# Two clears moved ahead of a weight split, and one value product issued earlier

**Profiler page.** How to read it: one execution, slowest core, us unless ns; L and a number is a source line. 1 busy time by engine, 2 the same in 40 slices (tenths; PEclk the granted TensorE clock), 3 DMA queues, 4 the chain that set the end, 5 groups by cost and what they waited for, 6 DMA issues and landing times.

```text
span 369.4 us, 7518 instructions; the slowest of 8 cores (365.6 to 369.4 us)
## 1 busy us (share of the span) xinstructions
PE 328.1 (89%) x2677; PEld 190.4 (52%) x2677; DVE 276.6 (75%) x646; ACT 268.0 (73%) x789; POOL 247.2 (67%) x283
## 2 busy tenths in 40 slices
PE   4986899899989977899999998899999999997855
PEld 4873566566656654799333343434354444353334
DVE  2695877877687753575899778798889888988671
ACT  1344776678667665207746499999999999999981
POOL 3281687557544647305999605689988998899982
PEclk9998999999999999899999999999999999999988
DMA  5250020322403011103000000000000000000000
GB/s 154 104 116 2 2 44 25 61 38 47 84 2 55 3 32 28 30 2 85 1 2 0 0 0 4 0 0 18 0 14 2 15 1 16 1 15 2 15 1 28
DMA packets 7241, 9.68 MB, mean 26 GB/s; under 512 B 1306, under 2 KB 4516, under 8 KB 7204
## 3 DMA queue, kind: packets, MB, share of 16 engines
q1 hardware_dynamic: 6256, 8.66, 10.3%
q10 hardware_dynamic: 948, 0.55, 0.5%
HBM read 3.69 MB, written 1.06 MB: 13 GB/s over the span
## 4 chain that ended last, share of the span: by engine, by line
PE 46%; ACT 30%; DVE 17%; issue 3%; DMA 2%; SPq 1%; POOL 1%
ACT junk L1255 13%; ACT z_ring L1267 8%; PE ps L420 5%; PE ps L698 5%; PE ps L422 4%; PE ps L421 4%; PE ps L599 4%; PE ps L427 4%; DVE z_ring L1069 3%; PE ps L583 2%; PE ps L569 2%; ACT big L1152 2%; PE ps L547 2%; PE ps L766 2%; DVE big L892 2%
## 5 line engine op out<-in xcount | busy, mean ns | idle before, releaser
L1409 POOL TENSOR_TENSOR acc<-z_ring,acc 128x512 f32<-128x512 f32 x69 | 87.9, 1274 | 15.2 <-ACT z_ring L1267 8.2
L1069 DVE SCALAR_TENSOR_TENSOR z_ring<-ps,ssq,rows_bc 128x256 f32<-128x256 f32 x208 | 86.3, 478 | 1.8
L1255 ACT ACTIVATE junk<-ps 128x256 f16<-128x256 f32 x208 | 81.1, 467 | 0.8 <-PE ps L756 0.5
L1267 ACT ACTIVATE z_ring<-z_ring 128x1024 f32<-128x1024 f32 x52 | 59.9, 1158 | 1.1 <-DVE z_ring L1069 1.1
L1255 ACT ACTIVATION_READ_ACCUMULATOR junk<-ps 128x1 f32 x208 | 58.1, 292 | 0.0
L1341 POOL TENSOR_TENSOR big<-big,rz 128x512 f32<-128x512 f32 (+1 forms) x28 | 26.2, 936 | 43.2 <-DVE rz L907 43.0
L753 PE MATMUL ps<-big,ot 128*128 128x512 f16 x104 | 39.5, 380 | 7.4 <-DVE z_ring L1069 7.4
L1392 POOL TENSOR_TENSOR z_ring<-w_taps,feat 128x512 f32<-128x512 f32 x20 | 27.5, 1398 | 19.1 <-ACT feat L1189 19.1
L754 PE MATMUL ps<-big,ot 128*128 128x512 f16 x104 | 39.4, 379 | 0.0
L901 DVE TENSOR_TENSOR big<-ps,big 128x256 f16<-128x256 f32 (+1 forms) x28 | 10.9, 390 | 29.0 <-ACT big L1159 29.0
L1152 ACT ACTIVATE big<-ps 64x512 f32<-64x512 f32 x49 | 28.6, 584 | 2.3 <-PE ps L569 2.0
(11 more groups left out here) (207 smaller groups left out, 847.5 us busy)
## 6 DMA issues: line engine op xcount, KB each, us to landing
z_ring<-z_ring SPq DMA_DIRECT2D x6, 256.0 KB, 3.7
res_even<-z_ring SPq DMA_DIRECT2D x4, 256.0 KB, 4.0
out<-out_sb SPq DMA_DIRECT2D x8, 128.0 KB, 2.1
feat<-in_w_qkv SPq DMA_DIRECT2D x1, 768.0 KB, 8.4
w_taps<-taps_apart SPq DMA_DIRECT2D x12, 64.0 KB, 3.2
res_odd<-z_ring SPq DMA_DIRECT2D x3, 256.0 KB, 4.2
x_pix<-in_x SPq DMA_DIRECT2D x4, 128.0 KB, 5.4
x_pix<-in_x ACTq DMA_DIRECT2D x4, 128.0 KB, 5.0
```

Source lines behind the costliest of these rows:

```text
L1069: last = V.scalar_tensor_tensor(z_ring[:, slot, u, at], ps[:, pair_bank(2 * p + u), at], ssq[:, slot, 2, n:n + 1], rows_bc[:, 0, :], ALU.m ...
L1255: last = A(junk[:, g % 4 * 2 + o, :], ps[:, pair_bank(g), o * C:(o + 1) * C], ACT.Square, accum_out=ssq[:, g // 2 % ZR, 0, n:n + 1])
L1267: A(z, z, ACT.Prelu, alpha=NEG_SLOPE).then_inc(S["l_ready"], 1)
L1409: G.tensor_tensor(acc[:, u, :], *terms, ALU.add).then_inc(S["l_added"], 1)
```

**Starting point.**

| what | value |
|---|---|
| time, median of 3 runs | 371.06 us (371.02 to 371.23) |
| profiled execution, span of its slowest core | 369.4 us |
| spans of the 8 cores | 365.6 to 369.4 us |
| PE busy | 328.1 us (89%) |
| DVE busy | 276.6 us (75%) |
| ACT busy | 268.0 us (73%) |
| POOL busy | 247.2 us (67%) |
| chain that ended last, by engine | PE 46%, ACT 30%, DVE 17%, issue 3%, DMA 2% |

**Reference program.**

```python
x = x + L0(gn(x), w_qkv, w_out, b_out, rel_h, rel_w)
x = x + L1(gn(x), W, conv_w, conv_b, ln_gamma, ln_beta)

# L0: attention in windows of 8x8 pixels, stride 4: 7x7 overlapping windows
qkv = einsum('bnwlc,oc->bnwlo', windows, w_qkv)        # 8 heads of 32
dots = q @ k.T * scale + (bias_h + bias_w)[..., None]
out = softmax(dots) @ v
res[window pixels] += out @ w_out.T + b_out            # windows are added up

# L1: per pixel and image row the most similar pixel of that row is looked up,
# then a convolution of 7 taps along the rows, LayerNorm, leaky ReLU, mean
A = norm @ diag(W) @ norm.T
top = feat[argmax(A over the columns of each row)]
y = conv7(top) + conv_b
out = mean(leaky_relu(layernorm(y) * ln_gamma + ln_beta))
```

**Modification.** In PE's order the value products of step 0 are issued in step 0, between its scores and the first quarter of the next band's projection, and not in step 1 after that step's quarter. All other steps stay as they are. In GpSimd's program the two clears stand ahead of the wait for the normalisation's coefficients (`gn_coef`) and the split of the weights, behind a wait for `su_max_taken`, which DVE signals early in setup. They stood after the split.

```diff
@@ PE, the loop over the steps t = (band b, step s) @@
-                if b + 1 < BANDS:
+                if b + 1 < BANDS and t:
                     project(b + 1, s, use)
-                if 1 <= t <= ALL_STEPS:
-                    project_values(t - 1)
+                if t == 0 or 2 <= t <= ALL_STEPS:
+                    project_values(max(t - 1, 0))
                 if 2 <= t < ALL_STEPS + 2:
                     turn_probs(t - 2)
+                if t == 0:
+                    project(1, 0, use)
                 if 3 <= t < ALL_STEPS + 3:
                     sums(t - 3)
@@ GpSimd, setup @@
             own(G.memset(bias_map[:], 0.0))
+            pool.wait_ge(S["su_max_taken"], 1)
+
+            G.memset(w_taps[:], 0.0).then_inc(S["su_taps_cleared"], 1)
+            G.memset(res_odd[:], 0.0).then_inc(S["res_cleared"], 1)
 
             pool.wait_ge(S["gn_coef"], 1)
             pool.wait_ge(S["w_in_loaded"], 16)
...
             G.tensor_copy(earlier[:], earlier_in)
-
-            G.memset(w_taps[:], 0.0).then_inc(S["su_taps_cleared"], 1)
-            G.memset(res_odd[:], 0.0).then_inc(S["res_cleared"], 1)
```

**After the run.** The kernel needs nearly the same time, 0.22% less.

The changed kernel takes 370.28 us (median of 11 runs) against 371.06 us before, ratio 0.9978 with a 95% interval of 0.9969 to 0.9987: a gain of 0.8 us, where 2.1 us were forecast. The profiled execution has a span of 368.4 us on its slowest core (core 4), against 369.4 us (core 2) before.

What follows compares the result with a forecast made beforehand. Between 22 and 46 us no engine's throughput was taken to bound, but the handovers among PE, ACT and DVE, with DVE last. 1.6 + 0.5 = 2.1 us off 371.1 gave 369.0 us, range 367.5 to 370.3.

Steps and rivals of the forecast that it cites:

- the hold that was to be removed: DVE's fourteen-element operation at 22.86 us takes 3.30 us, read as held by GpSimd's two clears until 26.1 us.
- 0.5 us of clock: Clock term at the next band's projection, 32.99 us: 1.1 us at an even chance, counted as 0.5 us.
- About 1.6 us off the chain: With the clears at about 6 us, DVE keeps up with ACT and PE's product group at 27.50 us needn't wait.
- What is saved here should reach the end: Between 22 and 46 us the last engine sets the attention's start, then PE is nearly always busy; savings carry through.
- If the clock then stays up, another 1.1 us; an even chance: Projection at 32.99 us: idle before it shortened to about 2.9 us; six products then save 0.18 us each.
- The rivals that were named: Ways to a slower kernel: later low clock from PE's idle, or DVE's statistics held; near 372.2 us, chance slower 0.06.
- DVE's statistics at 9.5 us: Rival in setup: the moved clears hold these statistics and the gain is eaten; near 372.2 us, chance slower 0.06.
- low pieces did come later on more cores: Rival: the low clock comes later, in the stretch PE bounds; near 372.2 us, chance slower 0.06.
- PE's longer idle time in the next step: Same rival's reason: PE's idle in the next step grows by 0.66 us, the value products' time; chance slower 0.06.

**Why the prediction was half right.**

The direction was right, and so was the hold that was to be removed; the size was not: 2.1 us forecast, 0.8 measured. The forecast added 1.6 us at the start of the attention and 0.5 us of clock. Measured were 1.46 us, nothing, and 0.7 us lost on the way to the end.

- **Main cause of the measured gain.** Two clears of GpSimd, 1.8 us each, held back DVE's small tensor_scalar operations: fourteen elements took 3.30 us and ended as the second clear did. Moved to 6.3 us, ahead of the weights' split, they hold nothing, and the fourteen elements take 0.22 us. With the clears moved alone the kernel took 370.42 us against 371.01 before; with the value products moved alone 371.04. With the clears left in place and the three DVE operations written with a second tensor input it took 370.36 us. Right as predicted.
- **"About 1.6 us off the chain."** Measured from the coefficients' signal to the first scores: 13.16 us before on every core, 11.46 after on two cores, and up to 12.09 on the others, which now wait for the second staging DMA of the first band's tokens. That is 1.70 us less, and 1.46 on average. The term was nearly right; the DMA, which the forecast didn't look at, had been hidden behind the wait for DVE and takes 0.24 us of it. Why it lands late on some cores stays open.
- **"What is saved here should reach the end."** This step failed, and it is the main cause of the small gain: it put the clock's answer to an earlier start at nothing. Behind the first scores the cores of the profiled executions lose 1.0 us on average, in stretches whose work is unchanged, by the granted clock. It is low (1.2 GHz for 2.4) in some pieces: on all cores between 30 and 38 us, on some near 150 us and near the end, and near 72 us on 2 of 8 cores after the change (1.7 us each) and on none before. Over all executions the clock withheld from a core (its span times the missing share of the clock) is 4.42 us before and 5.66 after, and by how core spans go with it within one kernel, 0.7 us for each us, that costs about 0.9 us, an estimate. That this takes the rest of the gain is borne out by a pair in which idle products keep PE busy ahead of the first low piece, so that it is gone on all 16 cores: the kernel before with them takes 370.81 us and the changed one 369.10, 1.8 us apart after allowing for their runs of before, where the plain pair is 0.8 us apart; in that pair the clock withheld falls, from 4.20 to 3.27 us. The low piece near 72 us goes with the earlier start: without idle products it is on 13 of 32 cores in four kernels whose first scores come 11.5 to 12.1 us after the coefficients' signal, and on none of 16 in two where they come at 13.16. Why an earlier start brings it there is not shown. It is not a fixed toll either: in the kernel before, the filling took 0.9 us out of one stretch and the later pieces gave all of it back.
- **"If the clock then stays up, another 1.1 us; an even chance."** The size was right for the changed kernel, which got 1.2 us faster with the idle time filled; the kernel before gained 0.1 us by the same filling. The chance was too high: shortening the idle time from 3.56 to 2.80 us by the value products kept the clock up on none of 8 cores in the changed kernel, on 1 of 8 in the same kernel with the later staging DMAs held back, and on 2 of 8 with the value products moved alone. The 0.5 us came to nothing.
- **The rivals that were named.** DVE's statistics at 9.5 us were not held (1.30 us for two, as before), and low pieces did come later on more cores, which was named as a way to a slower kernel. They ate part of the gain and not all: of the 1.46 us, 0.8 are left in the median. Whether PE's longer idle time in the next step (1.32 us for 0.79), which the forecast named as the reason, had a part in it is doubtful: the piece near 72 us came as well, on 3 of 8 cores, with the clears moved alone, and there that idle time is 0.3 to 0.4 us.

The Trainium skill, page TensorE: Matmul & The Clock Gate, section "What's actually happening", says that the gate has two states, 1.2 and 2.4 GHz, and that where the clock changes varies from run to run of one kernel. The traces agree: core 4 had a mean granted clock of 0.977 in one execution of the changed kernel and 0.994 in another. Cores of one execution differ too, in where the clock falls, and their spans lie between 364.2 and 368.4 us.

**What to carry to other kernels.**

A tiny DVE operation that takes microseconds and ends exactly with a GpSimd instruction is probably held by it, and moving one of the two shows it. Move the GpSimd work into idle time, or, where that work is a clear, give the DVE operation a form with two SBUF inputs (here worth the same 0.6 to 0.8 us; GpSimd work that also reads was not tried). When an engine's wait is removed, look for what was hidden behind it: here a DMA for which six of eight cores then waited 0.1 to 0.6 us. On a kernel whose PE idles now and then, a shift of one or two microseconds can be taken or given back by the granted clock; judge it on all cores, cut at fixed instructions, before crediting or blaming a step.

**What the runs showed of the hardware.**

- A clear (memset) by GpSimd holds a tensor_scalar of DVE between SBUF tiles until it ends: 3.30 instead of 0.22 us behind two clears, 0.43 instead of 0.17 us behind a clear of 0.53 us. In the same place scalar_tensor_tensor and tensor_tensor with two SBUF inputs take 0.15 to 0.16 us, and a reduction of one SBUF tile 0.15. Statistics that read PSUM are not held: they take 1.30 us for two, with or without a clear in their first 0.3 us.
- Low clocks move: with the first one taken away by idle products, one appeared 40 us later on 3 of 8 cores in the kernel before, where no core had it, and stayed on 2 of 8 in the changed kernel. Since the slowest core counts, low pieces on one core are enough to set the time: with the first one gone, the changed kernel's cores took 363.2 to 367.5 us.
